# An attention block with experts behind it: denominators in column quarters, eight banks for the first projections, and the last inverses spread by TensorE

## The diff under test

The denominators of a pair are made as four products of 32 by 256 (two heads, two halves of the columns), each in its own quarter of the partitions of the bank. They are inverted where the copy leaves them, without the first trip over DRAM, and stored by four transfers. The inverse of the first sequences is taken at gap 1 in place of gap 3.

The seven loads of weights go out together, each into a place of its own, and the values' weights are split half by half behind the first projections. The five first projections and the five first products for the values write eight banks in turn, `slot`, `osum`, `den` and `piece`. The stores of queries and keys are put in the order in which their parts are made. TensorE no longer waits for the small loads ahead of its loop. VectorE does so, and ScalarE and TensorE wait for them at the first denominators and the first output.

For the last sequence the inverses don't go over DRAM. VectorE multiplies them by a mask for each pair, TensorE spreads them over the partitions by a product with a matrix of ones and zeros, and VectorE multiplies from PSUM. The last output goes pair by pair into four banks, and the two groups of turned rows go to two banks.

```diff
-INVERT_GAP, NORM_GAP, MOMENTS_GAP, CENTRE_GAP, RSTD_GAP = 3, 6, 24, 26, 25
+INVERT_GAP, NORM_GAP, MOMENTS_GAP, CENTRE_GAP, RSTD_GAP = 1, 6, 24, 26, 25
 COPY_UNIT, DEN_UNIT = 3, 2
+QH = N // 2
...
-        den_out, den_in, inverted, inv_out = sem("den_out"), sem("den_in"), sem("inverted"), sem("inv_out")
+        inverted, inv_out = sem("inverted"), sem("inv_out")
...
+        first_bank = [slot[0][:, 0, :], slot[0][:, 1, :], slot[1][:, 0, :], slot[1][:, 1, :], osum[0][:, :],
+                      osum[1][:, :], den[:, :], piece[:, :], osum[0][:, :], osum[1][:, :]]
+        spread_bank = [den, osum[0]]
+
+        def staged(n):
+            return att[:, 8 + n, :] if n < 3 else att[:, 2 * (n - 3):2 * (n - 3) + 2, :]
+
+        def out_bank(t):
+            return slot[t // 2][:, t % 2, 0:D]
...
             def send(b, m):
-                sp.wait_ge(piece_read, nth(b, "qk", 2 if m == 0 else 4) + 1)
...
-                for c in range(4):
-                    sp.dma_start(k_rows[b % 2, heads, c, :, :],
-                                 (kh, kl, kh, kl)[c][:, m, :].bitcast(F32)).then_inc(kq_sent, 16)
-                    sp.dma_start(q_rows[b % 2, heads, c, :, :],
-                                 (qh, ql, ql, qh)[c][:, m, :].bitcast(F32)).then_inc(kq_sent, 16)
+
+                def low_made(i):
+                    if b == 0:
+                        sp.wait_ge(first_low, i + 1)
+                    else:
+                        sp.wait_ge(piece_read, nth(b, "qk", i) + 1)
+
+                sp.wait_ge(qk_hi, 5 * b + 3 * m + 1)
+                for c in (0, 3):
+                    sp.dma_start(q_rows[b % 2, heads, c, :, :], qh[:, m, :].bitcast(F32)).then_inc(kq_sent, 16)
+                low_made(3 * m)
+                for c in (1, 2):
+                    sp.dma_start(q_rows[b % 2, heads, c, :, :], ql[:, m, :].bitcast(F32)).then_inc(kq_sent, 16)
+                sp.wait_ge(qk_hi, 5 * b + (3, 5)[m])
+                for c in (0, 2):
+                    sp.dma_start(k_rows[b % 2, heads, c, :, :], kh[:, m, :].bitcast(F32)).then_inc(kq_sent, 16)
+                low_made((2, 4)[m])
+                for c in (1, 3):
+                    sp.dma_start(k_rows[b % 2, heads, c, :, :], kl[:, m, :].bitcast(F32)).then_inc(kq_sent, 16)
...
-            def spread_den(b):
-                sp.wait_ge(den_copied, b + 1)
-                sp.dma_start(den_rows[0:PAIRS, :], den_sb[0:PAIRS, :]).then_inc(den_out, 16)
-                sp.dma_start(den_rows[PAIRS:H, :], den_sb[HD:HD + PAIRS, :]).then_inc(den_out, 16)
-                sp.wait_ge(den_out, 32 * (b + 1))
-                if b > 0:
-                    sp.wait_ge(inv_out, 16 * b)
-                sp.dma_start(den2[:, :], den_rows.rearrange("h (c n) -> (h c) n", n=H * N // P)).then_inc(den_in, 16)
...
-                sp.wait_ge(inv_out, 16 * (b + 1))
+                for s in range(2):
+                    for c in range(2):
+                        at = 32 * (2 * s + c)
+                        sp.dma_start(inv_rows[PAIRS * s:PAIRS * s + PAIRS, QH * c:QH * c + QH],
+                                     den_sb[at:at + PAIRS, :]).then_inc(inv_out, 16)
 
             def load_inverse(b, g):
                 n = b * PAIRS // 2 + g
...
                 for s in range(2):
...
-            for n, (kind, c) in enumerate(CHUNKS):
-                if n >= 2:
-                    sp.wait_ge(w_split, 2 * (n - 1))
-                src = wqk_in[:, c, :] if kind == 0 else wv_in[:, c, :]
-                sp.dma_start(w[:, n % 2, 0, 0:src.shape[1]], src).then_inc(w_loaded[n % 2], 16)
+            for n in range(7):
+                src = wqk_in[:, n, :] if n < 3 else wv_in[:, n - 3, :]
+                sp.dma_start(staged(n), src).then_inc(w_loaded[n], 16)
             for m in range(2):
                 send(0, m)
                 gather(0, m)
+            load_rows(0)
...
             sp.wait_ge(zeroed, 1)
-            for i in range(D // zrow.shape[1]):
-                sp.dma_start(ybuf[0:1, i * zrow.shape[1]:(i + 1) * zrow.shape[1]], zrow).then_inc(small_loaded, 16)
-            load_rows(0)
-            sp.wait_ge(small_loaded, 16 * (3 + D // zrow.shape[1]))
+            sp.dma_start(ybuf[0:1, :], zrow).then_inc(small_loaded, 16)
             for b in range(B):
...
                 if b > 0:
-                    spread_den(b - 1)
+                    store_inverse(b - 1)
                 gather(b, 2)
                 if b > 0:
-                    store_inverse(b - 1)
...
-            spread_den(B - 1)
-            store_inverse(B - 1)
-            for g in range(PAIRS // 2):
-                load_inverse(B - 1, g)
...
+            pool.memset(den_sb[:, :], 0.0).then_inc(zeroed, 1)
...
+            pool.memset(onehot[:, 31:32], 1.0).then_inc(consts, 1)
+            groups = of_group[:, :, :].rearrange("p c (s n) -> p c s n", s=2)
+            pool.affine_select(out=groups, in_=groups, compare_op=ALU.is_ge, fill=0.0, base=0,
+                               pattern=[[-32, 2], [-64, 2], [0, HD]], channel_multiplier=1).then_inc(consts, 1)
+            pool.wait_ge(consts, 4)
+            pool.affine_select(out=groups, in_=groups, compare_op=ALU.is_ge, fill=0.0, base=31,
+                               pattern=[[32, 2], [64, 2], [0, HD]], channel_multiplier=-1).then_inc(consts, 1)
...
+            def copy_first(t):
+                act.wait_ge(first_full, 5 + t + 1)
+                act.activation(values[:, t, 0:512], first_bank[5 + t], ACT.Copy).then_inc(first_copied, 1)
+
             def copy_values(b, c, t):
...
             def copy_den(b):
                 act.wait_ge(den_full, PAIRS * (b + 1))
                 if b > 0:
-                    act.wait_ge(den_out, 32 * b)
-                act.activation(den_sb[:, :], den[:, :], ACT.Identity, bias=EPS_Z).then_inc(den_copied, 1)
+                    act.wait_ge(inv_out, 64 * b)
+                else:
+                    act.wait_ge(small_loaded, 64)
+                act.activation(den_sb[:, :], den[:, 0:QH], ACT.Identity, bias=EPS_Z).then_inc(den_copied, 1)
...
+            def split_qk(n):
+                hi, lo = (t[:, n, :, :].rearrange("p k n -> p (k n)") for t in (wqk_h, wqk_l))
+                dve.wait_ge(w_loaded[n], 16)
+                dve.tensor_copy(hi, staged(n)).then_inc(w_split, 1)
+                dve.wait_ge(w_split, 2 * n + 1)
+                dve.tensor_tensor(lo, staged(n), hi.bitcast(F32), ALU.subtract).then_inc(w_split, 1)
+
+            def split_v(c, n):
+                hi, lo = (t[:, n // 2, n % 2, 512 * c:512 * c + 512] for t in (wv_h, wv_l))
+                src = staged(3 + n)[:, c, :]
+                dve.wait_ge(w_loaded[3 + n], 16)
                 dve.tensor_copy(hi, src).then_inc(w_split, 1)
-                dve.wait_ge(w_split, 2 * n + 1)
+                dve.wait_ge(w_split, 6 + 2 * (4 * c + n) + 1)
                 dve.tensor_tensor(lo, src, hi.bitcast(F32), ALU.subtract).then_inc(w_split, 1)
...
             def invert(b):
-                dve.wait_ge(den_in, 16 * (b + 1))
-                dve.reciprocal(den2[:, :], den2[:, :]).then_inc(inverted, 1)
+                dve.wait_ge(den_copied, b + 1)
+                dve.reciprocal(den_sb[:, :], den_sb[:, :]).then_inc(inverted, 1)
...
+
+            def pick(p):
+                if p == 0:
+                    dve.wait_ge(inverted, B)
+                    dve.wait_ge(paired, 1)
+                dve.tensor_scalar(inv[:, p // 2, QH * (p % 2):QH * (p % 2) + QH], den_sb[:, :], of_pair[:, p:p + 1],
+                                  None, ALU.mult).then_inc(picked, 1)
+
+            def normalise_last(p):
+                n = (B - 1) * PAIRS + p
+                dve.wait_ge(spread, p + 1)
+                dve.wait_ge(att_copied, n + 1)
+                dve.tensor_tensor(att[:, n % ATT, :], att[:, n % ATT, :], spread_bank[p % 2][:, :],
+                                  ALU.mult).then_inc(normalised, 1)
+
+            def residual_last(t):
+                dve.wait_ge(out_full, t + 1)
+                if t == 0:
+                    dve.wait_ge(y_loaded, 16 * B)
+                dve.tensor_tensor(y[:, t, :], out_bank(t), y[:, t, :], ALU.add).then_inc(out_read, 1)
+                dve.wait_ge(out_read, t + 1)
+                dve.bn_stats(stats[:, t, :], y[:, t, :]).then_inc(y_step, 1)
...
-            for n in range(len(CHUNKS)):
-                split_chunk(n)
-            for i in range(5):
+            for n in range(3):
+                split_qk(n)
+            for i in range(3):
                 low_qk(0, i)
-            dve.wait_ge(consts, 3)
+            split_v(0, 0)
+            low_qk(0, 3)
+            split_v(0, 1)
+            low_qk(0, 4)
+            split_v(0, 2)
+            split_v(0, 3)
+            for n in range(4):
+                split_v(1, n)
+            dve.wait_ge(consts, 5)
+            dve.tensor_reduce(of_pair[:, :], ident[:, :].rearrange("p (g q) -> p q g", g=4)[:, 0:PAIRS, :], AX.X,
```

(143 more changed lines are left out.)

25 lines of the change are left out of this document (7 added, 18 removed).

## What the kernel has to compute

```python
q, k, v = (x @ W.T for W in (Wq, Wk, Wv))            # 16 heads of 16, 16 and 64 columns
k_enc, v_enc = x[:, :128] @ Wk_enc.T, x[:, :128] @ Wv_enc.T
A  = tril(taylor(q) @ taylor(k).T)                   # taylor(x) = [1, x / 2, outer(x, x) / (4 sqrt 2)]
A2 = taylor(q) @ taylor(k_enc).T
z  = 1.0 / (rowsum(A) + rowsum(A2) + EPS)
x  = layernorm(x + ((A @ v + A2 @ v_enc) * z) @ Wout.T)
logits = x @ wr + br                                 # then each row goes to its best expert
x  = layernorm(x + gate * (gelu(x @ w1[e] + b1[e]) @ w2[e] + b2[e]))
```

## Baseline

| | before |
|---|---|
| median of three executions | 1259.55 us (1258.03 to 1260.37) |
| the profiled execution, its own time | 1259.57 us |
| its span | 1257.8 us |
| TensorE busy, share of the span | 1092.6 us, 87% |
| VectorE busy | 681.5 us, 54% |
| ScalarE busy | 428.2 us, 34% |
| GpSimd busy | 592.1 us, 47% |
| TensorE busy in the first 38 us, granted clock | 13.23 us, 0.73 |
| TensorE busy from 38 to 79 us, granted clock | 19.66 us, 0.71 |
| TensorE busy from 439 to 536 us (97 us), granted clock | 90.78 us, 0.98 |
| TensorE busy from 828 to 880 us (52 us), granted clock | 25.62 us, 0.69 |

### Its profile

How to read it: one execution, slowest core, us unless ns; L and a number is a source line. 1 busy time by engine, 2 the same in 40 slices (tenths; PEclk the granted TensorE clock), 3 DMA queues, 4 the chain that set the end, 5 groups by cost and what they waited for, 6 DMA issues and landing times. The chain is left out here.

```text
span 1257.8 us, 16168 instructions
## 1 busy us (share of the span) xinstructions
PE 1092.6 (87%) x5008; PEld 632.5 (50%) x5009; DVE 681.5 (54%) x1033; ACT 428.2 (34%) x804; POOL 592.1 (47%) x568
## 2 busy tenths in 40 slices
PE   2479999999998998998998998937269999999994
PEld 2234445545544544544544544415237776666663
DVE  4238685576577478468468468532613333333332
ACT  1235543443353353344343344300022333333331
POOL 0147764564566465555456466610013444444442
PEclk7779998999999999999998999957589999999997
DMA  3633444344333344343434424030590010011010
GB/s 108 218 112 114 170 144 168 111 139 137 140 103 125 133 140 143 117 163 113 147 134 114 174 86 132 1 103 17 221 372 26 29 33 31 30 33 31 28 32 0
DMA packets 56865, 137.52 MB, mean 109 GB/s; under 512 B 8197, under 2 KB 12294, under 8 KB 54504
## 3 DMA queue, kind: packets, MB, share of 16 engines
q1 hardware_dynamic: 53064, 127.47, 30.0%
q0 software_dynamic: 3744, 9.31, 2.4%
HBM read 90.09 MB, written 47.58 MB: 109 GB/s over the span
## 5 line engine op out<-in xcount | busy, mean ns | idle before, releaser
L359 ACT ACTIVATE w<-slot 128x1024 f32<-128x1024 f32 (+1 forms) x256 | 235.0, 919 | 222.5 <-PE slot L606 222.0
L319 POOL TENSOR_TENSOR wsum<-w 128x1024 f32<-128x1024 f32 x64 | 162.5, 2539 | 270.3 <-DVE w L450 270.3
L622 PE MATMUL osum<-w,values 128*64 128x512 f32 (+3 forms) x1280 | 253.9, 492 | 15.4 <-ACT att L378 13.9
L447 DVE SCALAR_TENSOR_TENSOR w<-w,mask 128x256 f32<-128x256 f32 (+1 forms) x192 | 204.0, 1062 | 112.6 <-ACT w L359 111.7
L450 DVE TENSOR_SCALAR w<-w 128x1024 f32<-128x1024 f32 (+3 forms) x256 | 182.8, 718 | 54.9 <-ACT w L359 54.9
L578 PE MATMUL piece<-wo,att 128*128 128x256 f32 x512 | 131.5, 414 | 27.8 <-DVE att L459 18.1
L322 POOL TENSOR_TENSOR wsum<-wsum,w 128x768 f32<-128x768 f32 x64 | 118.5, 1851 | 64.6 <-DVE w L450 64.2
L1082 PE MATMUL down<-w,active 128*128 x624 | 144.9, 386 | 2.6 <-ACT active L1028 2.4
L1094 PE MATMUL up<-w,rowsT 128*128 x312 | 142.3, 599 | 0.7 <-ACT rowsT L1017 0.7
L606 PE MATMUL slot<-qop,kop 64*128 64x512 f32 (+3 forms) x640 | 126.3, 425 | 17.9 <-DMA attention_rows<-den 14.1
L1028 ACT ACTIVATE active<-upT,b 128x128 f32<-128x128 f32 x312 | 84.7, 382 | 157.5 <-PE upT L1106 157.5
(11 more groups left out here) (134 smaller groups left out, 1093.3 us busy)
## 6 DMA issues: line engine op xcount, KB each, us to landing
kop<-k_rows SPq DMA_DIRECT2D x32, 640.0 KB, 4.5
qop<-q_rows SPq DMA_DIRECT2D x32, 512.0 KB, 5.6
inv<-inv_rows SPq DMA_DIRECT2D x64, 256.0 KB, 4.0
w<-in_w SPq DMA_DIRECT2D x16, 1024.0 KB, 9.2
k_rows<-kh SPq DMA_DIRECT2D x32, 320.0 KB
k_rows<-kl SPq DMA_DIRECT2D x32, 320.0 KB
q_rows<-qh SPq DMA_DIRECT2D x32, 256.0 KB
q_rows<-ql SPq DMA_DIRECT2D x32, 256.0 KB
```

The lines of the kernel that those rows point to most:

```text
L319: pool.tensor_tensor(dst, src[:, :, 0:N], src[:, :, N:2 * N], ALU.add).then_inc(wsummed, 1)
L359: act.activation(w[:, n % 2, :, at:at + cols], slot[u % 2][:, :, 0:cols], ACT.Square, bias=HALF_ROOT).then_inc(squared, 1)
L447: dve.scalar_tensor_tensor(src[:, :, 0:cut], src[:, :, 0:cut], 0.5, mask[:, 0:cut].unsqueeze(1).to_broadcast([P, 2, cut]), ALU.add, ALU.mu ...
L622: last = pe.matmul(osum[n % 2][HD * s:HD * s + HD, q0:N], values[:, j, h * HD:h * HD + HD], w[:, n % 2, s, at:at + N - q0], start=(u == 0) ...
```

## A guess before measuring

TensorE was taken to bound the attention loop, and transfers and single banks the stretches ahead and behind. From 1259.5 us, 33 us (start), 2 us (loop) and 10 us (end) were taken off: about 1214 us, range 1194 to 1227 us.

## On the chip

Change in run time: -3.5%.

The kernel after takes 1216.76 us as a median of four executions (1213.65 to 1217.47), for 1259.96 us of the kernel before beside it (1258.03 to 1260.97). The ratio is 0.9654, with a 95% interval of 0.9633 to 0.9675: some 43 us less. The span of the profiled execution fell from 1257.8 to 1211.9 us.

What follows compares the result with a forecast made beforehand.

Steps and rivals of the forecast that it cites:

- The start, forecast at 33 us: Ahead of the loop: first scores 20 us earlier, plus 13 us from first-pair work under the small loads' wait.
- the first five projections follow each other at about 3 us each: Start: with eight banks, at the low clock; keys done near 17 us, scores near 32 us, 20 us earlier.
- the 15 us that the prediction let it have: Start: queue of stores and gathers between keys near 17 us and first scores near 32 us, 21.7 us before.
- The second step: Start: the 14.1 us wait for small loads moves to VectorE, TensorE works the first pair under it; 13 us more.
- The loop, forecast at 2 us: Denominators as eight matmuls of half the columns for four in 1.03 us: little change, 2 us less over 64 pairs.
- a limit by instruction: Loop: eight short matmuls, seen at 1.08 us, gain little over the four taking 1.03 us; 2 us over 64 pairs.
- the lucky case: Loop, lower side of the time: the quarters may overlap fully and halve the 1.03 us.
- The statement that TensorE sets the pace in the whole loop: Attention loop: a change there counts only by TensorE's own time; the loop term was 2 us less.
- The end, forecast at 10 us: Behind the loop: first output matmul 15 us earlier, 7.4 us added for spreading, some waits gone; net 10 us less.
- the 32 spreading matmuls: End: added TensorE work at 0.23 us each, 7.4 us set against the gain.
- the term for the output: End: waits between output groups (1.6 us) and between turned tiles fall away, last residuals come bunched; within net 10 us.
- The rival: Loop: column quarters don't run side by side, 53 us more over 64 pairs, about 1268 us; chance of slower 0.03.

## Looking back

### Why the prediction was right, and where it was off

The prediction was 1214 us, from 33 us less at the start, 2 us less in the loop and 10 us less at the end. Measured were 1216.8 us, 43.2 us less than the kernel before. The direction and the total are right; the terms are 29.5, 0.4 and 14.5 us in the traces, and 1.5 us in the routing and experts, which the change doesn't touch. Most of this 1.5 us comes with the new end (377.2 us with it, 378.4 us with the old end put back into the whole change), and its cause stays open. The traced execution of the kernel after was 3.1 us faster than its median, so these four add up to 45.9 us.

The main cause of the outcome is the start and the end of the attention, where chains of transfers and waits on a single bank had left TensorE idle. The new start alone took 1231.9 us, 27.3 us less than before. The new end is worth up to 16.6 us: the whole change with the old end put back took 1233.6 us, and in the traces 15.7 us of the difference lie behind the last denominators. The denominators in quarters and in place, alone, took 1257.2 us, 2.0 us less than before.

**The start, forecast at 33 us.** It was argued in two steps. That the first five projections follow each other at about 3 us each, so that the first scores come 20 us earlier, held: they came at 33.0 us for 52.9 us. It held by two errors against each other. The projections were faster than 3 us each, as TensorE reached its full clock at the second of them (a pair of 512-column matmuls took 1.06 us, then 0.63 us) and the keys were done at 14.6 us, not 17; the queue of stores and gathers behind them, 21.7 us before, took 18.4 us, 3.4 us more than the 15 us that the prediction let it have without a reason. By the Trainium skill ("TensorE: Matmul & The Clock Gate", Part 1) the array runs at 2.4 GHz once it has been kept busy and falls to half of it when idle, and the rows of this start agree. The second step was that "TensorE does the first pair's work under" the wait for the small loads, for 13 us more. It was right up to the first denominators (33.3 us earlier) and mis-sized by the rest of that wait. VectorE still stood 9.2 us for these loads, TensorE 3.3 us behind it and then ran slowly, and the next pair took 15.6 us for 10.9 us. That took 4.7 us back. With this one wait moved to the router's first logits, the pair took 10.6 us and the kernel 1208.0 us, 6 us less than the whole change, which shows that this wait held the start back.

**The loop, forecast at 2 us.** The forecast was close (0.4 us measured between the first and the last copy of the denominators), but the step under it failed, and that it was close is luck. The step was that a limit by instruction would leave eight short matmuls as slow as four long ones, since eight matmuls of 128 columns took 1.08 us. The trace shows 0.64 us for 1.03 us, and when the eight were made a second time right behind, that cost 0.46 us. What the prediction had as the lucky case, products of half the time, came about, and the time of the loop did not fall with it. Quarters at four column positions run side by side, and the neighbours that the estimate was taken from had pairs of positions only. The Trainium skill ("TensorE: Matmul & The Clock Gate", Part 3) tells of matmuls at different tile positions running at the same time in one array, and these times agree. The gain of 0.30 us for a pair, 19 us for 64, then didn't reach the end, for two reasons the prediction didn't have. The first is that TensorE waits for VectorE in three of the eight pairs. In the third and fourth of a sequence VectorE is the full engine (23.5 of 25 us busy), and those pairs took 28.9 us for 28.5 us before. In the seventh TensorE waits 0.55 us for VectorE, for 0.25 us before, and the pair takes 10.8 us as before. With the products made twice, 29 us of work added only 14.6 us to the loop, which bears it out; no run changed VectorE's work. The second is seen, and its cause isn't settled: where one sequence passes into the next, a stretch of 3.3 us at 1.2 GHz appears in every one of the six sequences in the middle in the kernel after and with the quarters alone, for one in six without quarters, and that step takes 10.9 us for 10.1 us. A stretch costs about 1.3 us: the step took 9.9 us in the kernel before where it was missing and 11.2 us where it stood. It comes with the quarters alone and not with the start alone, but more TensorE work didn't take it away in four of six sequences. The statement that TensorE sets the pace in the whole loop was thus too wide: it does so in the first, second, fifth and sixth pair of eight, which gave 0.3 us each, and in the eighth the low clock hid the gain (9.6 us in a sequence of the kernel with the wait moved that had no such stretch, for 9.9 us before).

**The end, forecast at 10 us.** The steps were right in the main: the first output matmul started 14.4 us sooner after the copy of the last denominators, for 15 us forecast, and the 32 spreading matmuls cost about what was said (0.86 us for four of them, 7 us in all). Too small was the term for the output. Its first group had taken 6.66 us at the low clock before (granted clock 0.55), for 3.72 us of the next, and now no part of it ran so slowly (granted clock 1.00). From the first output matmul to the last, with three quarters of the spreading in between, it took 19.3 us (803.76 to 823.02 us), as the output alone had before (848.06 to 867.4 us). The estimate charged the spreading in full, though a quarter of it lies ahead of the first output matmul and so is already inside the 14.4 us, and counted nothing for the clock. The measured end is 14.5 us shorter. The inverse in place gave none of it: with the old end behind it, the loads of the inverses went out 6.09 us after the copy, for 6.05 us before. The reciprocal stood behind the logits of the sequence before in VectorE's program and started 1.6 us after the copy had ended.

**The rival**, that the column quarters don't run side by side and cost 53 us, didn't happen: the products got faster, 0.64 us for 1.03 us.

The terms erred by -3.5, -1.6 and +4.5 us and nearly cancelled. That the total is within 3 us is partly luck.

### What to carry to other kernels

Fill the head and the tail of a kernel whose loop is full: both are chains of waits, and there a second bank or a path by TensorE in place of DRAM counts in full. A wait that many loads share belongs at the first instruction that reads one of them, for each engine by itself; here moving it from the head of VectorE's loop was worth 6 us. Before a saving on the fullest engine is multiplied by the number of rounds, look in each part of a round at which engine is full there. And an instruction at the head of a chain that everything waits for should not stand behind another's result in its engine's program, as the last reciprocal still does here by 1.6 us; no run moved it.

### What was not expected of the hardware

- Four matmuls of 32 output columns at four column positions, with 256 columns streamed and in two passes each, take 0.46 us a set when one set follows another, and 0.64 us from the first start to the last end; two of 64 output columns at 512 columns took 1.03 us from start to end for the same result.
- With less work for TensorE its lower clock appeared more often: at one place of each sequence the same matmuls took 1.97 us for 1.08 us (granted clock 0.52), with no gap in TensorE's work just ahead.
- A reciprocal of 256 columns took 1.74 us, one of 64 columns 0.55 us, and four small stores 1.3 us of the issuing queue.
